# First norm and q, k, v projection merged into one block of two token halves, with the first half modulated in the scan's block and the modulation rows made in the LSTM's closing block

### What is the reference?

```python
x = x + mamba(lstm(x, cond))                  # 2 x 1024 tokens, width 256
ada = t_emb @ w_ada + b_ada                   # six rows: shift, scale, gate, twice
xn = layer_norm(logmap0(x))
xm = expmap0(xn * (1 + sc_msa) + sh_msa)      # "modulated"
q, k, v = (to_heads(plin(xm, w, b)) for w, b in ((w_q, b_q), (w_k, b_k), (w_v, b_v)))   # 16 heads of 16
attn = softmax(logmap0(q) @ logmap0(k).T / 4) @ logmap0(v)
x = mobius_add(x, expmap0(g_msa * logmap0(plin(from_heads(expmap0(attn)), w_o, b_o))))
# then a second norm, a feed forward in hyperbolic space, and a gated one
# plin(x, w, b) = expmap0(logmap0(x) @ w + b); logmap0, expmap0 scale a vector by a function of its length
```

### Which lines change?

- The LSTM's closing block also makes pick and the six ada rows: VectorE adds the bias first, TensorE multiplies 12 broadcast columns by the identity ahead of its count for the check of the segments, ScalarE copies the results.
- The scan's block starts the load of w_qkv, and at its end VectorE and ScalarE norm and modulate the first four tiles, around the additions of the last four.
- The first norm and q/k/v are one block (norm_qkv). It turns and projects tiles 0 to 3 while tiles 4 to 7 are normed; k of tiles 0 to 3 has its head scales first and is scaled by GpSimd, the rest by VectorE; the f16 halves are written straight into their doubled places, by ScalarE or, for vectors 5, 7 and 9, VectorE. Centring and multiplying by the scale row are one instruction, and so are the factor and the shift row. The bias row, ident16 and all later weights are loaded from the start of this block.
- The own tiles of x1 are picked in heads_out; the own tiles of the turned vector are picked from vT.

The diff, cut to its core (the order of the work on each engine of the new block is shown, most of its small functions are not):

```diff
@@ -583,6 +586,8 @@
             @block.vector
             def _(dve):
                 V = nc.vector
+                dve.wait_ge(ada_sum, 6 * KD * KD)
+                V.tensor_tensor(adaT[:, :], ps_ada[:, 0:6 * KD], b_ada[:, :], ALU.add).then_inc(added, 1)
...
@@ -598,12 +603,26 @@
                                 AX.X, ALU.min).then_inc(compared, 1)
                 dve.wait_ge(counted, 1)
                 V.tensor_scalar(differs[:, :], ps_count[0:1, 0:1], P - 0.5, None, ALU.is_lt).then_inc(moved, 1)
-                dve.wait_ge(ada_sum, 6 * KD * KD)
-                V.tensor_tensor(adaT[:, :], ps_ada[:, 0:6 * KD], b_ada[:, :], ALU.add).then_inc(moved, 1)
-                dve.wait_ge(moved, 2)
+                dve.wait_ge(moved, 1)
+            @block.scalar
+            def _(act):
+                for q in range(PARTS):
+                    nc.scalar.activation(pick[:, q, :], ident[:, :], ACT.Copy, scale=own[:, q:q + 1]).then_inc(taken, 1)
+                for part in range(6):
+                    act.wait_ge(spread, part // 2 + 1)
+                    nc.scalar.activation(ada[:, part, :], ROW_BANKS[part // 2][:, part % 2 * D:part % 2 * D + D], ACT.Copy,
+                                         bias=1.0 if part in (1, 4) else 0.0).then_inc(taken, 1)
+                act.wait_ge(taken, PARTS + 6)

             @block.tensor
             def _(pe):
+                pe.wait_ge(added, 1)
+                for c in range(6 * KD):
+                    last = nc.tensor.matmul(ROW_BANKS[c // 4][:, c % 4 * P:c % 4 * P + P], adaT[:, c:c + 1].broadcast_to([P, P]),
+                                            ident[:, :], start=c % 4 == 0, stop=True, skip_group_check=True)
+                    if c % 4 == 3:
+                        last.then_inc(spread, 1)
                 pe.wait_ge(compared, 8)
                 nc.tensor.matmul(ps_count[0:1, 0:1], all_agree[:, :], ones[:, :], start=True, stop=True).then_inc(counted, 1)

...
@@ -1015,6 +1037,11 @@
                             act.wait_ge(S["scan"], r * CI)
                             nc.scalar.activation(state[:, (r - 1) % DS, :], hh[:, (r - 1) % 2, :, L - 1:L]
                                                  .rearrange("p c t -> p (c t)"), ACT.Copy).then_inc(S["kept"], 1)
+                act.preload_act_table_set("natural_log_exp_and_others")
+                first.roots(act)
+                first.logs(act)
+                first.factor(act)
...
@@ -1171,9 +1198,19 @@
                     nc.vector.tensor_tensor(hc[:, c, :], hh[:, r % 2, c, :], cb[:, r % 3, :], ALU.mult).then_inc(S["hc_v"], 1)
                 for c in range(CI):
                     gate(NCH - 1, c)
+                dve.wait_ge(S["x1"], TL)
+                first.statistics(dve)
                 for i in range(TL):
+                    first.weigh(dve, i)
+                    if i == 1:
+                        first.limit(dve)
+                first.slope(dve)
+                add_out(NCH - 1, 0)
+                first.shifted(dve)
+                for i in range(1, TL):
                     add_out(NCH - 1, i)
                 dve.wait_ge(S["x1"], NT)
+                dve.wait_ge(first.S["v"], TL)


...
+    def statistics(self, dve):
+        V, S, c, n = self.nc.vector, self.S, self.col, self.n
+        for i in range(n):
+            V.bn_stats(self.stats[:, i, :], self.x[:, i, :]).then_inc(S["stats"], 1)
+        for i in range(n):
+            dve.wait_ge(S["stats"], i + 1)
+            V.bn_aggr(self.mv[:, i, :], self.stats[:, i, :]).then_inc(S["mv"], 1)
+        dve.wait_ge(S["mv"], n)
+        mean, var = self.mv[:, :, 0], self.mv[:, :, 1]
+        self.after(V.tensor_tensor(c["n2"], mean, mean, ALU.mult), dve, "link_v", self.link_v)
+        self.after(V.tensor_tensor(c["n2"], c["n2"], var, ALU.add), dve, "link_v", self.link_v)
+        V.tensor_scalar(c["n2"], c["n2"], float(D), EPS * EPS, ALU.mult, ALU.max).then_inc(S["n2"], 1)
...
+    def weigh(self, dve, i):
+        if i == 0:
+            dve.wait_ge(self.S["mv"], self.n)
+        self.nc.vector.scalar_tensor_tensor(self.v[:, i, :], self.x[:, i, :], self.mv[:, i, 0:1], self.ada[:, self.shift + 1, :],
+                                            ALU.subtract, ALU.mult).then_inc(self.S["weighed"], 1)
...
+    def shifted(self, dve):
+        V, S, c = self.nc.vector, self.S, self.col
+        dve.wait_ge(S["f"], 1)
+        self.after(V.tensor_tensor(c["f"], c["f"], c["s"], ALU.mult), dve, "link_v", self.link_v)
+        for i in range(self.n):
+            dve.wait_ge(S["weighed"], i + 1)
+            V.scalar_tensor_tensor(self.v[:, i, :], self.v[:, i, :], c["f"][:, i:i + 1], self.ada[:, self.shift, :],
+                                   ALU.mult, ALU.add).then_inc(S["v"], 1)
...
             def _(pool):
...
-                nc.gpsimd.memset(vs[:, :, :, HD:HD + 1], 1.0).then_inc(S["pad"], 1)
-                nc.gpsimd.memset(vs[:, :, :, HD + 1:], 0.0).then_inc(S["pad"], 1)
-                pool.wait_ge(S["alpha"], 4)
-                for i in range(TK):
-                    xi, slot, half = vector(i)
-                    nc.gpsimd.tensor_tensor(xi, xi, row(nh[:, 2 * slot + half, :], HD), ALU.mult).then_inc(S["scaled"], 1)
-                pool.wait_ge(S["pad"], 2)
+                pool.wait_ge(S["alpha"], 1)
+                for i in range(G):
+                    xi, n = vector(i)
+                    nc.gpsimd.tensor_tensor(xi, xi, row(nh[:, n, :], HD), ALU.mult).then_inc(S["k_pool"], 1)
+                for i in range(G):
...
             def _(pe):
-                pe.wait_ge(w_landed, 16 * 3)
...
+                def project(i):
+                    pe.wait_ge(S["turned"], i // 2 + 1)
                     if i >= 4:
                         pe.wait_ge(S["x"], i - 3)
-                    if i < NT:
+                    for k in range(KD):
+                        last = nc.tensor.matmul(ps[:, i % 4, :], vT[:, k, i * P:(i + 1) * P], w[:, k, D:],
+                                                start=k == 0, stop=k == KD - 1)
+                    last.then_inc(S["full"], 1)
...
+                def select():
+                    pe.wait_ge(S["turned"], NT // 2)
+                    for q in range(PARTS):
                         for k in range(KD):
-                            last = nc.tensor.matmul(ps[:, i % 4, :], vT[:, k, i * P:(i + 1) * P], w[:, k, D:],
-                                                    start=k == 0, stop=k == KD - 1)
-                    else:
-                        for t in range(OT):
-                            for k in range(KD):
...
+                def turn_pair(i):
+                    pe.wait_ge(S["lo"], i + 1)
...
                                                    ident16[:, :])
                     last.then_inc(S["t"], 1)

+                turn(0)
+                turn(1)
+                pe.wait_ge(w_landed, 16)
+                for i in range(G):
+                    project(i)
+                turn(2)
+                turn(3)
+                project(4)
+                project(5)
+                select()
+                project(6)
+                project(7)
+                project_own()
+                pe.wait_ge(S["ident"], 16)
+                for i in range(TK):
+                    turn_pair(i)
             @block.scalar
             def _(act):
...
+                act.preload_act_table_set("natural_log_exp_and_others")
+                lengths[0].squares(act)
+                take_turned(0)
+                take_turned(1)
+                second.roots(act)
+                lengths[0].root(act)
+                second.logs(act)
+                second.factor(act)
+                square(0)
+                square(1)
+                act.wait_ge(lengths[0].S["sq"], G)
+                lengths[1].squares(act, second.S["v"])
+                take_turned(2)
+                take_turned(3)
+                square(2)
+                square(3)
+                lengths[1].root(act)
+                act.wait_ge(lengths[1].S["sq"], G)
+                take_own()
+                alpha(0)
+                square(4)
+                square(5)
+                high(0)
+                square(6)
+                high(1)
+                square(7)
+                square(8)
+                alpha(1)
+                take_pair(0)
+                high(2)
+                take_pair(1)
+                high(3)
+                for i in range(G, TK):
+                    take_pair(i - 2)
+                    if i not in HIGH_DVE:
+                        high(i)
+                take_pair(TK - 2)
+                take_pair(TK - 1)
...
+                def high(i):
+                    wait_scaled(dve, i)
+                    dve.wait_ge(S["t"], i - 1)
+                    V.tensor_copy(twice(i, 0), doubled(vector(i)[0])).then_inc(S["hi_v"], 1)
...
+                def lower(i):
+                    wait_scaled(dve, i)
...
                     if i >= 2:
```

(176 more changed lines are left out.)

270 lines of the change are left out of this document (147 added, 123 removed).

### What does the profiler show before the change?

One profiled execution on the slowest core, in us unless ns is written; L12 is line 12 of the kernel. 1 busy time (PEld: TensorE's weight loads), 2 busy tenths in 40 slices (PEclk: granted clock), 3 DMA queues, 4 the chain that ended last, 5 costly groups with the idle time before them and its releaser, 6 DMA issues. The chain is left out here.

```text
span 776.9 us, 16482 instructions; the slowest of 8 cores (769.0 to 776.9 us)
## 1 busy us (share of the span) xinstructions
PE 593.7 (76%) x6035; PEld 361.5 (47%) x6044; DVE 572.9 (74%) x1133; ACT 411.3 (53%) x1128; POOL 228.9 (29%) x253
## 2 busy tenths in 40 slices
PE   4968899999949788887648877777755972363998
PEld 2545589998823233322113432225524221362887
DVE  2976678888828999999998998995575485523733
ACT  1487767777734446546623445433437974423422
POOL 0400011111100266656644766650121000000432
PEclk9968889999969899988858999999775885585999
DMA  8330000000000000000000000002199100000000
GB/s 193 115 83 3 2 4 5 5 4 4 5 5 2 0 0 1 0 0 0 1 0 0 0 1 0 0 1 79 39 301 336 49 1 0 1 0 3 1 1 15
DMA packets 12924, 24.52 MB, mean 32 GB/s; under 512 B 3232, under 2 KB 7840, under 8 KB 12832
## 3 DMA queue, kind: packets, MB, share of 16 engines
q1 hardware_dynamic: 12832, 23.34, 10.0%
HBM read 23.07 MB, written 0.26 MB: 30 GB/s over the span
## 5 line engine op out<-in xcount | busy, mean ns | idle before, releaser
L1028 POOL TENSOR_TENSOR hc<-hh,cb 128x512 f32<-128x512 f32 x126 | 164.3, 1320 | 139.9 <-DVE hh L1152 127.7
L905 PE MATMUL ps_y<-hc,ident 128*128 128x512 f32 x256 | 145.6, 667 | 30.1 <-POOL hc L1028 26.9
L1006 ACT ACTIVATE ps_a<-dt,a_neg 128x512 f32<-128x512 f32 x128 | 88.2, 690 | 113.0 <-DVE hh L1152 112.9
L905 PEld LDWEIGHTS ps_y<-hc,ident 128*128 128x128 f32 x256 | 48.1, 206 | 97.9 <-POOL hc L1028 78.2
L1152 DVE TENSOR_TENSOR_SCAN hh<-ps_a,state,bx 128x512 f32<-128x512 f32 x64 | 77.9, 1271 | 2.6 <-ACT ps_a L1006 2.5
L1126 DVE TENSOR_TENSOR bx<-uu,ps_r 128x2048 f32<-128x2048 f32 x32 | 72.8, 2275 | 9.0 <-issue 7.7
L1152 DVE TENSOR_TENSOR_SCAN hh<-ps_a,bx 128x512 f32<-128x512 f32 x64 | 74.7, 1206 | 1.8 <-ACT ps_a L1006 1.6
L471 POOL TENSOR_TENSOR hf<-og,tc 128x62 f32<-128x62 f32 (+2 forms) x66 | 21.0, 319 | 160.3 <-ACT tc L455 114.7
L373 PE MATMUL ps_o<-h,wq 128*128 128x32 f16 (+3 forms) x1216 | 48.7, 178 | 0.0
L406 PE MATMUL ps_if<-h,wq 128*128 128x64 f16 (+1 forms) x1024 | 41.4, 194 | 5.2 <-DVE h L501 0.9
L2024 PE MATMUL ps_gh<-g_in_bf,g_h 128*128 128x256 bf16 x384 | 42.1, 273 | 0.0
(11 more groups left out here) (368 smaller groups left out, 1358.5 us busy)
## 6 DMA issues: line engine op xcount, KB each, us to landing
g_h<-in_h1T SPq DMA_DIRECT2D x1, 4096.0 KB, 27.3
g_h<-in_h2T SPq DMA_DIRECT2D x1, 4096.0 KB, 38.6
w_f<-in_w_f SPq DMA_DIRECT2D x2, 1024.0 KB, 7.7
w_ada<-in_w_ada SPq DMA_DIRECT2D x1, 1536.0 KB, 8.1
xT<-in_xT SPq DMA_DIRECT2D x2, 512.0 KB, 8.5
wx<-in_Wx SPq DMA_DIRECT2D x2, 512.0 KB, 10.7
wh<-in_Wh SPq DMA_DIRECT2D x1, 1024.0 KB, 11.9
w_in<-in_w_in SPq DMA_DIRECT2D x1, 1024.0 KB, 8.4
```

Source lines behind the costliest of these rows:

```text
L905: nc.tensor.matmul(ps_y[:, c, :], ident[:, :], hc[:, c, :], start=False, stop=n == DS - 1, skip_group_check=True).then_inc(S["y"], 1)
L1006: nc.scalar.activation(ps_a[:, i % 2, :], dt[:, j, c, :], ACT.Exp, scale=a_neg[:, c, n:n + 1]).then_inc(S["ab"], 1)
L1028: nc.gpsimd.tensor_tensor(hc[:, c, :], hh[:, r % 2, c, :], cb[:, r % 3, :], ALU.mult).then_inc(S["hc"], 1)
```

### How long did it take before?

| what | us |
|---|---|
| time, median of 3 (range) | 784.4 (784.25 to 786.37) |
| the profiled execution: its own time | 778.8 |
| the same: span of the slowest core (of all 8) | 776.9 (769.0 to 776.9) |
| LSTM's closing block | 218.0 to 220.4 |
| last scan instruction; last addition to x1 | ends 521.7; 533.45 |
| first norm | 534.0 to 556.7 |
| q/k/v | 557.0 to 600.1 |
| attention | 600.3 to 638.3 |
| heads_out begins | 638.5 |

### Did it help?

Change in run time: -1.1%.

The kernel with the change took 774.55 us (median of 4, 770.45 to 777.71). The ratio of its times to those of the kernel before is 0.9888, with a 95% interval of 0.9842 to 0.9934: faster by 1.1%, some 9 us, 5 to 12 by the interval.

A forecast was written before the change was run, and what follows sets the result against it. The prediction took the kernel, where the change acts, as bound by a chain through several engines, none full. 12 us won less 4 for the rows less 4 for x1 gave 4 us faster, 780.5 us, range 775 to 787.5.

The forecast's parts named there:

- the block end 12 us earlier: Merged norm and q/k/v block: predicted to end at about 588 instead of 600, winning 12 us, the scan end's 1.9 included.
- The chain followed by durations: New block: bias at about 544, first head scales 557, second 575, last six vectors about 1.8 us each, end about 588.
- The twelve products for the six modulation rows: LSTM's closing block at clock 0.50: some 5 us of products, little hidden by the block's 2.4 us, so 4 us paid.
- the price of picking x1: heads_out at clock 0.50: nearly 7 us of products, ScalarE waiting for their sum before the squares, about 4 us late.
- the parts it did not name: Stages outside the merged block, scan's end, closing block and heads_out: no term given; attention was said not to change.
- 12 less 4 less 4: Whole kernel: 12 us won in the block, less 4 for the rows and 4 for x1, so 4 us faster, 780.5 us.
- the large term: The 12 us to be won by the merged block ending at about 588 instead of 600.

### Why the forecast came out as it did

The kernel got faster because the tokens' two halves overlap in one block, and because half of the norm stands where VectorE had been idle at the scan's end: norm and q/k/v took 53.45 us where they took 66.4, at the same granted clock (0.74 and 0.73). Putting the norm of the first half back into the block, its head start (the early scaling and splitting of its first two vectors) back behind the head scales of the second half, and the copy that doubles the f16 halves back into the path of each vector, all together, brought the block to 63.4 us: 10 of the 13 us, about 1.5 of them a slower clock in that run. Alone, the norm behind the scan was worth 5.7 us of the block (about 1.5 of them, too, a slower clock, and 1.45 more at the scan's end stand against it), the head start 3.65, the doubled writes 1.55. The other 3 us, or 4.5 with the clock taken out, were not taken apart; the rows and the picking of x1 that went elsewhere, the shorter modulation and one block border less are what is left for them.

Step by step:

- The forecast let the block end 12 us earlier, with the scan's end set against it. Measured: 13.0 less 1.45, so 11.5. The chain followed by durations held in its details: bias row at 546.9 (forecast 544), first head scales after the selection at 560.5 (557), second at 577.2 (575), last vector out at 590.8, all in a block that began at 537.6, where the forecast has it begin 1.7 us earlier. That the selection holds the first head scales was tested by letting the scales go first: the block got 2.1 us shorter, not the 5.4 of the wait, since ScalarE's queue had the same copy ahead of its next square. The Trainium skill ("Trainium Architecture — The Big Picture", section "Inside one NeuronCore") says that each engine has its own instruction stream and that engines meet only at semaphores. By that rule the trace agrees: a wait that is moved behind one instruction of an engine stands in front of the next, here 3.0 us of 5.4.
- The twelve products for the six modulation rows, put behind the LSTM, were to cost 4 us. Measured 3.35, the median of 8 cores between 2.5 and 4.5 us. They stand ahead of the count on which that block ends. On three cores they ran at a granted clock of 0.51 and took 5.5 us, near the forecast's 5; on five the first of them still had the higher clock, and they took 4.3 to 4.6. That the median came so near to the 4 us is in part chance.
- The step that failed is the price of picking x1 (the products with scaled identity matrices that select the core's own tiles) in heads_out. It was put at 4 us, because that stretch had a clock of 0.50 before and the products were sized for it, at nearly 7 us. They took 4.30, and heads_out grew by 1.7; with ScalarE's copy of their result put behind its two squares, the products that follow (w_o) began 1.1 us sooner. The clock that a stretch was granted while TensorE had little to do does not hold once it is given work there: it rose from 0.50 (1.2 GHz) to 1.00 (2.4 GHz) in the course of the products, at a mean of 0.83. The Trainium skill ("TensorE: Matmul & The Clock Gate", section "Part 1: The HAM clock gate") says that the clock is gated by how busy TensorE is. By that rule the trace agrees: w_o's four products behind them took 1.97 us when they began 2.7 us after the ones for x1 had ended, and 3.62 us when they began 3.8 us after. The distance alone does not decide it: in the kernel with the head scales ahead of the own tiles it was 3.8 us too, and w_o took 2.92 us on three cores. In the closing block, where TensorE had been idle for 3.3 us ahead of the products, the clock was at 0.50 from the first of them on core 3 and fell to 0.50 some 1.3 us into them on core 1; on core 3 the higher clock (0.92 in the 4 us behind them) came only when TensorE stood idle again. What sets the moment these runs do not tell.
- The forecast put no change into the parts it did not name. They came out 1.9 us shorter in sum (the way to the closing block -1.0, the scan +0.55, attention -0.3, behind the residual -1.15). In the six kernels with a part undone or moved, with the same code there, the stretch behind the residual was 124.15 to 129.7 us long and the closing block began at medians of 215.8 to 219.45 us, so this is no effect that a single profile can give to the change.

In sum 12 less 4 less 4 was forecast, 4 us; 11.5 less 3.35 less 1.7, with the 1.9 of the parts not named, is 8.4 us, beside the 8.8 of the ratio: twice the forecast. The measured 774.55 us lies 0.45 below the lower end of the forecast range of 775 to 787.5; by the ratio to 784.4 it is 775.6, just inside. The direction and the large term were right; half of the missing gain is the price of x1, the rest lies in stretches whose length changes by as much from one execution to the next.

### What carries over to other kernels?

When a stage is a chain through engines that are each idle for a third of it or more (TensorE was busy 41.7 and VectorE 44.1 of the 66.4 us), its length is the sum of what must come one after another, and moving a part of the tiles ahead of the others pays as far as their head start goes: read for each tile when it can begin the last loop of split, turn and copy, not how busy the engines are. When work moves to a quiet stretch, price it by who waits behind it in each engine's queue: the four products beside heads_out held it up by ScalarE's copy of their result, and with this copy behind ScalarE's squares the stage was shorter than without the products. Two changes of ScalarE's order (the head scales ahead of the own tiles' copy, the copy of x1 behind the squares) that made their stage 2.1 and 2.75 us shorter left the ratio of the whole kernel where it was (0.9887 and 0.9891 against 0.9888, each within about 0.5%), so a part of this size is read from stage lengths, and such a number is worth no more than the clock behind it: check the granted clock of the same stretch in both traces first.

### What did the runs show of the hardware?

- Work can pay for itself in clock. With the products for x1 in it and their copy moved out of the way, heads_out took 11.7 us, less than the 12.75 without those products, because w_o ran at 1.00 (1.97 us) and not at 0.57 (3.40 us before the change, 3.0 to 3.75 over the cores). Whether the whole kernel keeps the gain is not shown: its ratio did not move.
- A clock of 0.81 was granted for long stretches in which TensorE was busy nearly without a break; the traces hold it there as a value of its own. With the first half's norm in the merged block it was seen from the projections to the feed forward, on all 8 cores, in that kernel and in the one with three parts undone (0.81 in the projections of both), and the stretch behind the residual took 129.7 and 129.3 us where the others took 124.1 to 125.4. In the kernel whose two halves have their head scales together it stood before the LSTM's end, on cores 0, 1, 6 and 7 (0.81 from 100 to 180 us on core 0, and 1.00 on core 4), which reached the closing block at 223.2 to 223.9 us and not at 214.0 to 215.7. In three of the four executions of the changed kernel, too, some or all cores had a mean clock of 0.85 to 0.865, where the profiled one had 0.877 to 0.886; these have no trace that would show the value. Whether the kernel's shape brings it on or it was chance could not be told; it is why the time of the kernel with the norm put back (ratio 1.0008) overstates what that part is worth.
